# Pseudo-inverse of 32x32 blocks: eight passes over a body of three steps, with the convolution taken ahead of the loop

## The diff under test

The pseudo-inverse keeps its arithmetic, its 24 steps and its four chunks. What changes:

- `V`, `MM`, `GB` and `Q` are used as a ring of three slots of 8 groups: step `k` uses slot `k % 3`, and ScalarE writes the result of step `k` to the slot of step `k + 4`, which is that of step `k + 1`. Chunk 3 starts in the fourth slot and is copied by VectorE into the first one in step 0. ScalarE therefore waits for `MM` of step `k + 1`, and VectorE, ahead of `MM`, for the second product of step `k - 3`.
- TensorE's loop is a body of three steps run eight times and covers all 24 steps; the last iteration is no longer written out. It always makes both products in full width; the first products of steps 24 and 25, which nobody reads, are made too. The last four results go to `W`, in the storage of `A2T`.
- The first products of steps 0 and 1 are issued inside the loop over `s`, behind `R` of batch 4.
- The convolution is made ahead of the loop, with `A1` as weights (32 columns) and `Tt` as the 128 moving columns, 16 matmuls a batch, so that it comes out transposed; ScalarE copies the eight results to `CT`. `CC`, the 32 transposes, eight copies of `CC` and VectorE's four copies of `CT` are gone.

```diff
@@ TensorE
+            def both_products(k):
+
+                for n in range(GC):
+                    for q in range(4):
+                        i = first_of(k + 2, n, q)
+                    for q in range(4):
+                        j = second_of(k, n, q)
+                i.then_inc(PV_mm, 1)
+                j.then_inc(QM_mm, 1)
+
+            def convolution(b):
+
+                for h in range(H):
+                    i = mm(bank[CT_BANKS[b % 4]][quad(h % 4), N * (h // 4):N * (h // 4) + N], A1[:, b, h, :], Tt[:, h, :],
+                           start=True, stop=True)
+                i.then_inc(CT_mm, 1)
...
+                if s == B + 1:
+                    pe.wait_ge(sim1_shift, B)
+                    pe.wait_ge(V_ready, 2)
+                    pe.wait_ge(W0_ready, 1)
+                    first_product(0)
+                    first_product(1)
...
             for b in range(B):
+                pe.wait_ge(A1_ready, b + 1)
+                if b in (2, 3):
+                    pe.wait_ge(R_ready, B + b - 3)
                 if b >= 4:
...
+                    pe.wait_ge(CT_ready, b - 3)
+                convolution(b)
+            pe.wait_ge(CT_ready, 6)
+            with pe.Fori(1, steps // RING + 1) as r:
+                for i in range(RING):
+                    pe.wait_ge(V_ready, RING * r + i)
+                    pe.wait_ge(Q_ready, 1).then_inc(Q_ready, -1)
+                    both_products(i)
+
...
@@ ScalarE
+            for b in range(B):
+                act.wait_ge(CT_mm, b + 1)
+                nc.scalar.copy(CT[:, b], bank[CT_BANKS[b % 4]][:].rearrange("p (g n) -> p g n", g=HG)).then_inc(CT_ready, 1)
             for k in range(steps):
...
                 act.wait_ge(QM_mm, k + 1)
...
+                    act.wait_ge(MM_ready, k + 2)
+                    nc.scalar.mul(V[:, ring(k + CH)], ps, 0.25).then_inc(V_ready, 1)
...
@@ VectorE
                 dve.wait_ge(PV_mm, k + 1)
...
+                if k >= RING:
+                    dve.wait_ge(QM_mm, k - RING + 1)
...
+                if k == 0:
+                    settle()
+                    dve.wait_ge(MM_ready, 1)
+                    dve.wait_ge(V_ready, CH)
+                    dve.wait_ge(W0_ready, 2)
+                    step(v.tensor_copy(V[:, ring(RING)], V[:, GC * RING:GC * RING + GC]))
```

More of the change, by code:

```diff
@@ L26 @@
 GC = GROUPS // CH
+RING = 3
+PV_BANKS = (1, 2, 5)
+QM_BANKS = (6, 7, 0)
+CT_BANKS = (7, 0, 3, 4)
 NB = B * N // P + E - 1
@@ L229, in program, with ring @@
         steps = ITERS * CH
+        def ring(k):
+            return slice(GC * (k % RING), GC * (k % RING) + GC)
         def expert_numbers(engine, lo, hi):
@@ L548, in squares, with first_of, second_of, first_product @@
                 i.then_inc(P0_mm, 1)
+            def first_of(k, n, q):
+                g = GC * (k % RING) + n
+                return mm(bank[PV_BANKS[k % RING]][quad(q), 64 * n:64 * n + 64], V[quad(q), g, 0, :], V[quad(q), g],
+                          start=True, stop=True)
+            def second_of(k, n, q):
+                g = GC * (k % RING) + n
+                return mm(bank[QM_BANKS[k % RING]][quad((q + 2) % 4), 64 * n:64 * n + 64], Q[quad(q), g, :],
+                          MM[quad(q), g], start=True, stop=True)
+            def first_product(k):
+                for n in range(GC):
+                    for q in range(4):
+                        i = first_of(k, n, q)
+                i.then_inc(PV_mm, 1)
+            def both_products(k):
+                for n in range(GC):
+                    for q in range(4):
+                        i = first_of(k + 2, n, q)
+                    for q in range(4):
+                        j = second_of(k, n, q)
+                i.then_inc(PV_mm, 1)
+                j.then_inc(QM_mm, 1)
+            def convolution(b):
+                for h in range(H):
+                    i = mm(bank[CT_BANKS[b % 4]][quad(h % 4), N * (h // 4):N * (h // 4) + N], A1[:, b, h, :], Tt[:, h, :],
+                           start=True, stop=True)
+                i.then_inc(CT_mm, 1)
             pe.wait_ge(in_wfc, 16)
@@ L647, in first_product @@
[L647 to L689, removed]
@@ L706, in values @@
             def values(b):
+                if b == 3:
+                    pe.wait_ge(CT_ready, B)
                 if b >= 4:
@@ L957, in _ @@
                     nc.scalar.copy(R[:, b], bank[3 + b % 2][:].rearrange("p (g d) -> p g d", g=HG)).then_inc(R_ready, 1)
+            for b in range(B):
+                act.wait_ge(CT_mm, b + 1)
+                nc.scalar.copy(CT[:, b], bank[CT_BANKS[b % 4]][:].rearrange("p (g n) -> p g n", g=HG)).then_inc(CT_ready, 1)
             for k in range(steps):
[L959 to L966 removed]
                 act.wait_ge(QM_mm, k + 1)
[L968 to L975 removed]
+                ps = bank[QM_BANKS[k % RING]][:].rearrange("p (g w m) -> p g w m", g=GC, w=2)
+                if k >= steps - CH:
+                    c = k % CH
+                    nc.scalar.mul(W[:, GC * c:GC * c + GC, :], ps[:, :, 1, :], 0.25).then_inc(V_ready, 1)
+                else:
+                    act.wait_ge(MM_ready, k + 2)
+                    nc.scalar.mul(V[:, ring(k + CH)], ps, 0.25).then_inc(V_ready, 1)
             def values(b):
@@ L1164, in _ @@
             for k in range(steps):
-                c, last = k % CH, k >= steps - CH
-                g = slice(GC * c, GC * c + GC)
+                g = ring(k)
                 if k >= CH:
```

71 lines of the change are left out of this document (14 added, 57 removed).

## The computation

```
for _ in range(iters):                      # iters = 6, a is 32x32 for each of 128 (batch, head)
    az = a @ z
    z = 0.25 * z @ (13 * I - az @ (15 * I - az @ (7 * I - az)))
...
attn2_inv = moore_penrose_inverse(attn2)
out = attn1 @ attn2_inv @ (attn3 @ v)
res = conv_general_dilated(out, w_conv, ...)   # 13 taps along the tokens, one filter a head
out = (out + res) ... @ w_fc + b_fc
```

## Where the time went without the edit

| | us |
|---|---|
| median of the runs | 208.58 |
| the profiled execution's own time | 208.56 |
| its span | 206.8 |
| TensorE busy with matmuls | 180.9 (87%) |
| VectorE busy | 126.8 (61%) |
| ScalarE busy | 96.2 (47%) |
| products of the pseudo-inverse, L638 and L644, busy | 34.6 and 33.8 |
| convolution L624, transposes L697, busy | 7.4 and 3.7 |

### Profiler output for the unedited kernel

How to read it: one execution, slowest core, us unless ns; L and a number is a source line. 1 busy time by engine, 2 the same in 40 slices (tenths; PEclk the granted TensorE clock), 3 DMA queues, 4 the chain that set the end, 5 groups by cost and what they waited for, 6 DMA issues and landing times. The chain is left out here.

```text
span 206.8 us, 11316 instructions
## 1 busy us (share of the span) xinstructions
PE 180.9 (87%) x4970; PEld 157.8 (76%) x4970; DVE 126.8 (61%) x368; ACT 96.2 (47%) x265; POOL 70.7 (34%) x132
## 2 busy tenths in 40 slices
PE   0998987999999975489999699999999999999940
PEld 0976975767765665389999688999899989999940
DVE  0331898599998252449998534523568643878770
ACT  2422872588867521223443234614146528575620
POOL 5270000665657000000000004502112871788984
PEclk9999999999999998569999999999999999999995
DMA  5943000000000000000000000002980647778300
GB/s 185 366 136 111 3 0 0 3 6 3 0 3 0 3 3 6 3 3 0 0 0 2 6 3 3 3 3 65 375 162 0 204 144 198 223 197 241 101 2 4
DMA packets 15106, 14.34 MB, mean 69 GB/s; under 512 B 1334, under 2 KB 11473, under 8 KB 15075
## 3 DMA queue, kind: packets, MB, share of 16 engines
q1 hardware_dynamic: 14339, 12.83, 21.2%
q0 software_dynamic: 736, 1.06, 1.5%
HBM read 11.82 MB, written 2.53 MB: 69 GB/s over the span
## 5 line engine op out<-in xcount | busy, mean ns | idle before, releaser
L638 PE MATMUL banks<-V 32*32 32x64 f32 x1536 | 34.6, 234 | 6.4 <-issue 4.8
L644 PE MATMUL banks<-MM,WT 32*32 32x64 f32 (+1 forms) x1536 | 33.8, 231 | 3.0 <-issue 3.0
L638 PEld LDWEIGHTS banks<-V 32*32 32x32 f32 x1536 | 31.3, 109 | 6.7 <-issue 6.4
L644 PEld LDWEIGHTS banks<-MM,WT 32*32 32x32 f32 x1536 | 29.9, 108 | 5.7 <-issue 5.7
L972 ACT ACTIVATE V<-banks 128x512 f32<-128x512 f32 x20 | 11.9, 597 | 27.9 <-PE banks L644 27.9
L1181 DVE SCALAR_TENSOR_TENSOR MM<-V,banks 128x512 f32<-128x512 f32 x20 | 13.7, 687 | 15.0 <-PE banks L638 14.9
L375 POOL MEMSET WT<- 128x1950 f32 x1 | 1.7, 1735 | 59.5 <-PE banks L644 59.5
L1048 ACT ACTIVATE GG<-banks,b1T 128x128 f32<-128x128 f32 x60 | 17.0, 379 | 1.8 <-PE banks L868 1.8
L421 POOL DMA_INDIRECT out_x<-qkl,number_u x15 | 15.7, 1044 | 3.1 <-issue 3.1
L848 PE MATMUL banks<-E,GG 128*128 x120 | 16.2, 278 | 0.5 <-ACT GG L1048 0.5
L868 PE MATMUL banks<-qkl,GG 128*128 128x128 f32 x120 | 15.8, 277 | 0.1
(11 more groups left out here) (222 smaller groups left out, 425.6 us busy)
## 6 DMA issues: line engine op xcount, KB each, us to landing
GG<-in_L_ffn_w SPq DMA_DIRECT2D x15, 256.0 KB, 3.1
wqkv<-in_L_attn_w_qkv SPq DMA_DIRECT2D x3, 512.0 KB, 5.3
Tt<-padded_taps SPq DMA_DIRECT2D x1, 1024.0 KB, 6.7
sorted_tokens<-WT SPq DMA_DIRECT2D x1, 975.0 KB, 13.2
GG<-in_L_ffn_b SPq DMA_DIRECT2D x15, 64.0 KB, 4.2
WT<-sorted_tokens SPq DMA_DIRECT2D x1, 585.0 KB, 4.8
x_sb<-in_x SPq DMA_DIRECT2D x1, 512.0 KB, 3.9
wfc<-in_L_attn_w_fc SPq DMA_DIRECT2D x1, 512.0 KB, 6.8
```

Of the source, the lines that this page charges most:

```text
L638: return mm(bank[c % 2][quad(q), 64 * n:64 * n + 64], V[quad(q), g, 0, :], V[quad(q), g], start=True, stop=True)
L644: return mm(bank[2 + c % 2][quad((q + 2) % 4), 64 * n + w:64 * n + 64], Q[quad(q), g, :], MM[quad(q), g, 1 if last else 0:2, :], start=Tru ...
```

## Measured

Change in run time: -2.7%.

The changed kernel takes 202.85 us (median; 201.36 to 203.51) where the kernel before, beside it, takes 208.93 (208.45 to 212.67): a ratio of 0.9727, 95% interval 0.9678 to 0.9775. The profiled execution took 202.29 us against 208.56. Some executions of a kernel run over 1.5% longer than its fastest; medians here are over all executions, ratios over the fast ones.

The account below looks back on a forecast made before the run. TensorE was taken as the bound, with first-run code arriving in pieces of about 254 instructions per 3.8 us. The terms put `values` at 125.5 instead of 130.6 us, 5.1 less, so 203.5 from 208.56; range 201.9 to 206.1.

Parts of the forecast that it names:

- First products early: Steps 0 and 1, moved ahead of the rest of `R`: a 1.7 us halt for code, so 1.7 us lost.
- Convolution: Ahead of the loop, eight reshaped batches: 7.4 us, bounds 7.0 and 7.8, with ScalarE's copies fitting beside them.
- First round: Loop's first pass, three steps of first-run code: three pieces at 3.8 us each, ending at 94.3 us; four steps took 16.1.
- Warm rounds: Seven later loop passes over repeated code: 5.76 less one 1.37 step, 4.39 us each, 30.7 in all.
- half clock: Rival, in the repeated loop passes: TensorE at 1.2 GHz for two to four steps, 1.1 to 2.2 us more; chance 0.22.
- Behind the loop: Between loop and `values`: a wait for ScalarE's last scaling and two hand-overs, 0.5 us, so `values` starts at 125.5.
- The ring's waits: In the loop, added semaphore waits on VectorE and ScalarE: claimed to cost zero, with 0.09 us a step to give.
- the prediction's own sign: Test in the repeated loop passes: the claim of no wait cost is wrong if VectorE's pitch exceeds 1.37 us.
- faster code: Rival, from `R` through the loop's first pass: pieces every 3.46 us, 202.0 us, or 196.7 without halts; chance 0.15.
- VectorE's pace: Rival, in the loop: added waits make VectorE's step exceed 1.37 us, all 24 steps grow, up to 211 us; chance 0.06.
- the refetch at each jump: Rival, at the loop's end: every jump back fetches its code again, seven times 2.5 us, 221 us; chance 0.01.
- the gain given back: Rival, behind the loop: other work ending near 130 us holds `values`, nothing won, 208.6 us; chance 0.04.

Follow-up runs that it names:

- late version: Changed kernel with the first products of steps 0 and 1 moved behind the last `R`, still ahead of the convolution; 204.82 us.
- second run: The changed kernel run again, with no edit, beside other kernels; 202.54 us median, ratio 0.9675 to the kernel before.
- one-semaphore run: Changed kernel with TensorE waiting for one semaphore a step, raised by ScalarE, instead of two; 203.36 us.
- body of six: Changed kernel with a loop body of six steps run four times instead of three steps run eight times; 208.29 us.
- run with further waits: Changed kernel with already met waits added each step, two on VectorE ahead of `MM` and one on ScalarE; 203.33 us in one run.
- convolution alone: Kernel before with only the new convolution ahead of its four-step loop, old convolution and transposes gone, last iteration still written out; 212.33 us.

## Looking back

### Why the prediction held, point by point

The forecast was 203.5 us, and 202.85 came. From the first products to `values` it counted 57.3 us (68.2 to 125.5) and 56.9 came (67.50 to 124.37). But it held in part by errors that cancel. What the profiled execution gained beyond that, 0.65 us ahead of the change and 0.25 behind it, no part had forecast.

1. **First products early: the term that was mis-sized.** Forecast a halt of 1.7 us; there is none, and the rest of `R` took 5.19 us instead of 5.6 (together -2.1). The step that failed is the time of the next packet. It was put at 69.3, 1.1 us behind the first products' start, from the kernel before; it came in the slice at 67.3 to 67.95, around their start, and code was there in time. The traces of all runs say why: the packet goes with the place that TensorE has reached in the code, not with the time. It moves 1.28 to 1.39 us behind the last load of `R` of batch 4 in the four kernels with the old order, 0.49 to 1.07 in the ten with the new one, where the instructions behind that load run faster. The prediction had counted that a piece begins 6 instructions behind the first products' start, but took the packet's time from the old order. The 2.3 to 3.0 us from a packet to going on did not hold here either: TensorE goes on without a halt at 69.47, 1.7 us behind the packet. How much code it had in hand there isn't shown; that such a place is on the edge is seen in the late version, which halts twice.
2. **Convolution.** 7.22 us for 7.4; no halt in it, the copies beside it.
3. **First round.** 9.26 us for 9.4, with two halts of 2.40 and 2.30, forecast 2.4 each (1.83 and 2.03 in the second run). "One per halt" was read too smoothly from the earlier trace rows: there are five packets and four halts. The pieces of 254 instructions can be carried over to a kernel that has not run.
4. **Warm rounds: the other mis-sized term.** 32.5 us (91.13 to 123.66) for 30.7. About 1.0 is the half clock, which I had as a rival: behind the two sparse stretches the first warm round has a granted clock of 0.61 and takes 5.47 instead of some 4.5. It came with the forecast's time, since part 1 paid for it. The other 0.8 is the pitch: seven rounds of 4.5 instead of 4.39. I had subtracted a step of 1.37 from 5.76, and so kept the one step of 1.28, the one without an addition; in the new body the addition falls away in the step with the jump, and the steps are 1.40, 1.37 and 1.73. The one-semaphore run brings a step of 1.29 back.
5. **Behind the loop.** 0.71 us for 0.5: ScalarE's last scaling and the hand-overs. No other work held `values`.
6. **The ring's waits.** Zero, as forecast, and zero with three more of them a step. By the prediction's own sign, a pitch over 1.37, this part would be wrong (it is 1.40). The sign was badly chosen: with the same waits the body of six has a step of 1.27, and the rest is the addition. The row that was to price a met wait (0.04 us) shows one that had only just been met; the run with further waits is what measures it.

Sum of the errors: -2.1 - 0.2 - 0.1 + 1.8 + 0.2 = -0.4 us. Of the rivals, the half clock is real, at 1.0 us just under its forecast price of 1.1 to 2.2; faster code is half true (one halt did not come, the pace of pieces did not change); VectorE's pace, the refetch at each jump and the gain given back are refuted by the pitch with further waits, by the DMA share of 0.00 in warm rounds, and by the 76.1 us behind `values`' start. What the prediction never asked is what a part is worth singly. The expectation for the convolution alone did ask, counted the second bare halt, and still missed by 5 us and more: the halts in the new convolution and the half clock that ran into `values` were not in it.

### What to carry to other kernels

Count the instructions of code that runs once on the engine that bounds: with short matmuls each 254 instructions cost some 3.5 to 3.9 us, whatever work they do, so a short body run more often beats a long one (202.5 us for three steps, 208.3 for six, 249.5 for 24). Put long matmuls into cold code and short ones into loops, and before you take work out of a cold stretch, ask what its halts would be without it. Price a moved block not by its own duration alone but by what follows it: a slow block behind a dense one lets code get ahead (2 us here).

### What was not expected of the hardware

- Halts for code cost twice: after TensorE had been kept sparse, the granted clock fell to 0.50 (1.2 GHz) and stayed there into the first warm round, which had no halt (0.61 over 91.13 to 96.60 us, 1.0 us lost). In the convolution-alone kernel it took in the start of `values` (0.50 from 124.6 to 134.7 us); written out, 75 us on end.
- A body of 1536 TensorE instructions, six pieces, runs again without one packet, and its warm step is 1.43 us (8.6 / 6) against 1.50 in the body of three.
- An addition in TensorE's sequencer shows in the pitch of a loop: in the body of six the step without one takes 1.27 us, those with one 1.36 to 1.44. With one wait for a constant in place of two a warm round was 4.35 us (1.29 + 1.38 + 1.68) instead of 4.50.
